# The mixes' copies and the output moved to ScalarE, the state's add and one multiply to GpSimd, and a cast moved earlier

### What does this kernel compute?

```python
    def _L3_ffn_ref(x, Wq_pk, pk_keys, Wq, keys_table, values_table, Wo):
        ...
            sim = jnp.einsum('pbnhd,pkhd->pbnhk', q, pk_keys)
            scores, idx = jax.lax.top_k(sim, PK_TOPK)
            ...
            score = (scores[0][..., :, None] + scores[1][..., None, :]).reshape(b, n, HEADS, PK_TOPK * PK_TOPK)
            final_scores, pk_idx = jax.lax.top_k(score, FINAL_TOPK)
            final_indices = jnp.take_along_axis(index, pk_idx, axis=-1)
            final_scores = jax.nn.softmax(final_scores, axis=-1)
        ...
        k = jnp.einsum('bnhk,bnhkd->bnhd', kv_scores, keys_table[ind])
        v = jnp.einsum('bnhk,bnhkd->bnhd', kv_scores, values_table[ind])
        sim = jnp.einsum('bihd,bjhd->bhij', q, k)
        sim = jnp.where(causal, sim, neg)
        attn = jax.nn.softmax(sim, axis=-1)
        out = jnp.einsum('bhij,bjhd->bhid', attn, v)
        out = out.transpose(0, 2, 1, 3).reshape(b, n, HEADS * DIM)
        return out @ Wo
```

### What does the change do?

The three copies that lay out the mixes and the scaling of the attention's output go from VectorE to ScalarE, which does the output in four pieces, one for each sequence. The add of the output to the state goes to GpSimd, behind its 16 gathers. The cast of the places stands at p = 4 and no longer at p = 6. The multiply of the compared places by the candidates' row numbers goes to GpSimd, between its sum of rows and its gathers, and the reduction on VectorE that follows it stands at p = 9 and no longer at p = 8. New semaphores carry the hand-overs. The first unit's front and the last unit's back, not shown, are changed alike.

```diff
--- before.py
+++ after.py
@@ -1847,31 +1847,39 @@
         m = self.m
         at = slice(8 * second, 8 * second + 8)
         self.link(v, v.max_index(m.places[:, at], m.v16[:, DENSE, at], (m.cand2 if second else m.cand)[:, DENSE, :]))
-
-    def dve_chosen_rows(self, v, k, part):
-        m, s = self.m, self.s
-        if part == 0:
+        if second:
             self.link(v, v.tensor_copy(m.places32[:], m.places[:]))
-            self.link(v, v.tensor_tensor(m.chosen[:], spread(m.order[:], 1, TOPK), spread(m.places32[:], 2, CANDIDATES),
-                                         ALU.is_equal))
-        else:
-            self.link(v, v.tensor_tensor(m.chosen[:], m.chosen[:], spread(m.row_numbers[:], 1, TOPK), ALU.mult))
-            if m.backs:
-
-                v.wait_ge(s["rows_scaled"], TOPK * k)
-            self.link(v, v.tensor_reduce(m.rows32[:], m.chosen[:], AX.X, ALU.add))
-            v.tensor_copy(m.rows[:], m.rows32[:]).then_inc(s["rows_chosen"], 1)
+
+    def dve_compare(self, v, k):
+        m, s = self.m, self.s
+        v.tensor_tensor(m.chosen[:], spread(m.order[:], 1, TOPK), spread(m.places32[:], 2, CANDIDATES),
+                        ALU.is_equal).then_inc(s["places_known"], 1)
+
+    def pool_compare(self, pool, k):
+
+        m, s = self.m, self.s
+        pool.wait_ge(s["places_known"], k)
+        pool.tensor_tensor(m.chosen[:], m.chosen[:], spread(m.row_numbers[:], 1, TOPK), ALU.mult).then_inc(s["rows_compared"], 1)
+
+    def dve_chosen_rows(self, v, k):
+        m, s = self.m, self.s
+        v.wait_ge(s["rows_compared"], k)
+        if m.backs:
+
+            v.wait_ge(s["rows_scaled"], TOPK * k)
+        self.link(v, v.tensor_reduce(m.rows32[:], m.chosen[:], AX.X, ALU.add))
+        v.tensor_copy(m.rows[:], m.rows32[:]).then_inc(s["rows_chosen"], 1)
 
     def dve_row_weights(self, v, k):
         m, s = self.m, self.s
         if m.backs:
             v.wait_ge(s["rows_scaled"], TOPK * k)
-        v.tensor_scalar(m.row_weights[:], m.e16[:, DENSE, :], m.sum16[:, DENSE:DENSE + 1], None, ALU.mult).then_inc(s["rows_chosen"], 1)
+        v.tensor_scalar(m.row_weights[:], m.e16[:, DENSE, :], m.sum16[:, DENSE:DENSE + 1], None, ALU.mult).then_inc(s["rows_weighted"], 1)
 
     def pool_gather(self, pool, u, place):
 
         m, s = self.m, self.s
-        pool.wait_ge(s["rows_chosen"], 2 * u + 1)
+        pool.wait_ge(s["rows_chosen"], u + 1)
         if u:
 
             pool.wait_ge(s["rows_summed"], u)
@@ -1884,7 +1892,7 @@
     def act_scale_rows(self, a, u, first):
         m, s = self.m, self.s
         if u:
-            a.wait_ge(s["rows_chosen"], 2 * u)
+            a.wait_ge(s["rows_weighted"], u)
         for r in (first, first + 1):
             if u:
                 a.wait_ge(s[f"row_{r}_gathered"], 16 * u)
@@ -1950,14 +1958,17 @@
         for x in range(2):
             last = v.scalar_tensor_tensor(by_part[:, x, :, 1, :], scores[:, x], SCORE_MIN, by_part[:, x, :, 0, :], ALU.max,
                                           ALU.subtract)
-        self.link(v, last)
-
-    def dve_mixes(self, v):
-        m, s = self.m, self.s
+        last.then_inc(s["two_mixes_split"], 1)
+
+    def act_more_mixes(self, a, k):
+        m, s = self.m, self.s
+        a.wait_ge(s["two_mixes_split"], k)
+        if k > 1:
+            a.wait_ge(s["mixes_in_psum"], 2 * (k - 1))
         dense = slice(0, DENSE)
-        v.tensor_copy(m.split16[:, 2:4, dense, 0:KEYS], m.split16[:, 0:2, dense, 0:KEYS])
-        v.tensor_copy(m.split16[:, 2, dense, KEYS:2 * KEYS], m.split16[:, 1, dense, KEYS:2 * KEYS])
-        v.tensor_copy(m.split16[:, 3, dense, KEYS:2 * KEYS], m.split16[:, 0, dense, KEYS:2 * KEYS]).then_inc(s["scores_split"], 1)
+        a.copy(m.split16[:, 2:4, dense, 0:KEYS], m.split16[:, 0:2, dense, 0:KEYS])
+        a.copy(m.split16[:, 2, dense, KEYS:2 * KEYS], m.split16[:, 1, dense, KEYS:2 * KEYS])
+        a.copy(m.split16[:, 3, dense, KEYS:2 * KEYS], m.split16[:, 0, dense, KEYS:2 * KEYS]).then_inc(s["scores_split"], 1)
 
     def dve_factor(self, v, k):
 
@@ -1986,16 +1997,29 @@
         self.link(v, v.tensor_reduce(m.amax[:], m.msk[:].rearrange("p (b t) -> p b t", b=GS), AX.X, ALU.max))
         v.tensor_scalar(m.amax[:], m.amax[:], -F ** -0.5, None, ALU.mult).then_inc(s["attn_max"], 1)
 
-    def dve_out(self, v, k, group):
+    def dve_inverse(self, v, k):
         m, s = self.m, self.s
         v.wait_ge(s["attn_exp"], GS * k)
-        self.link(v, v.reciprocal(m.arec[:], m.asum[:]))
-        v.wait_ge(s["out"], k)
-        v.tensor_tensor(m.outw[:], m.ps[:, 7, 0:GS * F].rearrange("p (b f) -> p b f", b=GS),
-                        spread(m.arec[:], 2, F), ALU.mult).then_inc(s["out_added"], 1)
-        v.wait_ge(s["out_added"], k)
+        if k > 1:
+            v.wait_ge(s["out_added"], k - 1)
+        v.reciprocal(m.arec[:], m.asum[:]).then_inc(s["attn_inverse"], 1)
+
+    def act_out(self, a, k):
+        m, s = self.m, self.s
+        a.wait_ge(s["out"], k)
+        a.wait_ge(s["attn_inverse"], k)
+        if k > 1:
+            a.wait_ge(s["state_added"], k - 1)
+        for b in range(GS):
+            last = a.activation(m.outw[:, b, :], m.ps[:, 7, b * F:(b + 1) * F], ACT.Copy, scale=m.arec[:, b:b + 1])
+        last.then_inc(s["out_added"], 1)
+
+    def pool_state(self, pool, k, group):
+        m, s = self.m, self.s
+        pool.wait_ge(s["out_added"], k)
         state = m.h_all[:, bass.ts(group, GS * F)]
-        self.link(v, v.tensor_tensor(state, state, m.outw[:].rearrange("p b f -> p (b f)"), ALU.add))
+        pool.tensor_tensor(state, state, m.outw[:].rearrange("p b f -> p (b f)"), ALU.add).then_inc(s["state_added"], 1)
+        pool.wait_ge(s["state_added"], k)
 
 
 def first_front(nc, m, lay):
...
@@ -2156,8 +2181,12 @@
                         lay.act_scores(a, k, u % 2)
                     if p in (7, 8):
                         lay.act_attention(a, k, p - 7)
+                    if p == 9:
+                        lay.act_more_mixes(a, k)
                     if p == 11:
                         lay.act_probs(a, k)
+                    if p == 13:
+                        lay.act_out(a, k)
                     if p in (12, 14):
                         lay.act_mixes(a, k, other, int(p == 14))
                     if p == 15:
@@ -2169,7 +2198,9 @@
                 other = (u + 1) % 2
                 lay.pool_front(pool, u + 1, (j * UNITS + u + 2) % groups)
                 lay.pool_sum_rows(pool, u)
+                lay.pool_compare(pool, u + 1)
                 lay.pool_gather(pool, u, other)
+                lay.pool_state(pool, u + 1, (j * UNITS + (u + groups - 1)) % groups)
             lay.pool_end(pool, UNITS)
 
         @block.vector
@@ -2198,14 +2229,14 @@
                     if p == 6:
                         lay.dve_attention_max(v, k)
                         lay.dve_less_threshold(v, other)
-                        lay.dve_chosen_rows(v, k, 0)
+                        lay.dve_compare(v, k)
                     if p == 7:
                         lay.dve_split(v, k, other)
                     if p == 8:
-                        lay.dve_chosen_rows(v, k, 1)
-                        lay.dve_mixes(v)
                         lay.dve_factor(v, k)
                         lay.dve_row_weights(v, k)
+                    if p == 9:
+                        lay.dve_chosen_rows(v, k)
                     if p in (9, 10):
                         lay.dve_first8(v, k, u % 2, p - 9)
                     if p == 12:
@@ -2213,7 +2244,7 @@
                     if p in (11, 12):
                         lay.dve_strike8(v, u % 2, p - 11)
                     if p == 13:
-                        lay.dve_out(v, k, (j * UNITS + (u + groups - 1)) % groups)
+                        lay.dve_inverse(v, k)
                     if p in (14, 15):
                         lay.dve_second8(v, p - 14)
                     if p == 15:
```

More of the change, by code:

```diff
@@ L1573 @@
              "probs_turned", "probs_copied", "out", "out_added", "dve", "output_weights", "rows_chosen", "rows_summed",
-             "rows_sum_turned", "rows_added", "rows_scaled") + tuple(f"row_{r}_gathered" for r in range(TOPK))
+             "rows_sum_turned", "rows_added", "rows_scaled", "two_mixes_split", "attn_inverse", "state_added", "places_known", "rows_compared", "rows_weighted") + tuple(f"row_{r}_gathered" for r in range(TOPK))
     def __init__(self, m, groups, heads):
@@ L1849, in dve_places @@
         self.link(v, v.max_index(m.places[:, at], m.v16[:, DENSE, at], (m.cand2 if second else m.cand)[:, DENSE, :]))
-    def dve_chosen_rows(self, v, k, part):
+        if second:
+            self.link(v, v.tensor_copy(m.places32[:], m.places[:]))
+    def dve_compare(self, v, k):
         m, s = self.m, self.s
-        if part == 0:
-            self.link(v, v.tensor_copy(m.places32[:], m.places[:]))
-            self.link(v, v.tensor_tensor(m.chosen[:], spread(m.order[:], 1, TOPK), spread(m.places32[:], 2, CANDIDATES),
```

(21 more changed lines are left out.)

### What did one profiled run look like?

The page is one execution under the profiler, slowest core; times in us unless marked ns, Lnnn a source line. Parts: engine busy times, 40 slices in busy tenths (PEclk is TensorE's granted clock), DMA queues, the critical chain, the costliest instruction groups (busy, mean ns, idle before and its releaser), DMA issues. The chain is left out here.

```text
span 4307.8 us, 58111 instructions
## 1 busy us (share of the span) xinstructions
PE 3562.9 (83%) x17882; PEld 2189.1 (51%) x17882; DVE 3417.1 (79%) x10431; ACT 2207.4 (51%) x4733; POOL 1482.9 (34%) x1565
## 2 busy tenths in 40 slices
PE   3687979898989888588888788888788887888886
PEld 2455555555555554355555455555455554555554
DVE  5475766667575755799999899998889998999996
ACT  3234343433434341466666566665556665666664
POOL 0000000000000000466555555656455565555654
PEclk9888979798988888799999999999999999999998
DMA  4000000000000000111111111111111111111112
GB/s 119 6 1 7 1 7 1 7 1 7 1 7 7 1 7 14 36 54 33 51 31 29 53 31 30 53 33 32 47 32 31 50 33 34 46 32 33 54 31 35
DMA packets 56666, 120.35 MB, mean 28 GB/s; under 512 B 27520, under 2 KB 35968, under 8 KB 53888
## 3 DMA queue, kind: packets, MB, share of 16 engines
q0 software_dynamic: 33280, 68.22, 6.5%
q1 hardware_dynamic: 22896, 46.15, 3.6%
q10 hardware_dynamic: 144, 1.82, 0.1%
HBM read 115.06 MB, written 1.05 MB: 27 GB/s over the span
## 5 line engine op out<-in xcount | busy, mean ns | idle before, releaser
L1652 PE MATMUL ps<-wts,table 128*128 128x384 f32 x4096 | 1536.6, 499 | 0.0
L1726 ACT ACTIVATE exps<-ps,shift 128x768 f32<-128x768 f32 x1024 | 921.8, 900 | 970.6 <-PE ps L1638 945.0
L1881 POOL DMA_INDIRECT gathered<-table_rows_dram,rows x1040 | 993.3, 955 | 547.8 <-issue 295.9
L1770 DVE SCALAR_TENSOR_TENSOR wts<-ps,exps 128x768 f32<-128x768 f32 x1024 | 979.3, 956 | 187.3 <-DVE top L1793 55.3
L1652 PEld LDWEIGHTS ps<-wts,table 128*128 128x128 f32 x4096 | 773.9, 196 | 357.4 <-issue 31.4
L1638 PE MATMUL ps<-mixes,sel 128*128 128x384 f16 x2048 | 519.8, 337 | 338.1 <-DVE wts L1770 286.7
L2419 POOL IOTA order<- 128x54 int32 x1 | 0.2, 167 | 1715.4 <-PEq L2403 1715.4
L1904 POOL TENSOR_TENSOR gathered<-gathered 128x1024 f32<-128x1024 f32 (+2 forms) x192 | 337.8, 1759 | 487.2 <-ACT gathered L1892 477.2
L1090 PE MATMUL ps<-path,tree_w 128*128 128x512 f16 x2040 | 485.2, 389 | 1.7 <-ACT path L1216 1.1
L1638 PEld LDWEIGHTS ps<-mixes,sel 128*128 128x128 f16 x2048 | 168.0, 101 | 619.4 <-DVE wts L1770 430.1
L1892 ACT ACTIVATE gathered<-gathered,row_weights 128x128 f32<-128x128 f32 x1024 | 349.8, 392 | 0.0
(11 more groups left out here) (301 smaller groups left out, 5699.0 us busy)
## 6 DMA issues: line engine op xcount, KB each, us to landing
table<-table_dram SPq DMA_DIRECT2D x9, 2048.0 KB, 8.6
gathered<-table_rows_dram,rows POOLq DMA_INDIRECT x1040, 2.5
front<-head_dram SPq DMA_DIRECT2D x66, 128.0 KB, 2.1
path<-tree_w_dram SPq DMA_DIRECT2D x16, 512.0 KB, 8.4
room<-win_dram SPq DMA_DIRECT2D x9, 640.0 KB, 3.9
path<-wide_dram SPq DMA_DIRECT2D x1, 1920.0 KB, 12.1
packed<-pack_dram ACTq DMA_DIRECT2D x1, 1774.0 KB, 12.3
wo<-head_dram SPq DMA_DIRECT2D x64, 16.0 KB
```

The lines of the kernel that those rows point to most:

```text
L1652: pe.matmul(m.ps[:, 4 + u % 2, 0:NDENSE], m.table[:, table, c * 128:(c + 1) * 128], m.wts[:, (u * CHUNKS + c) % RING, :], start=c == 0, st ...
L1726: a.activation(m.exps[:, at, :], m.ps[:, at, 0:NDENSE], ACT.Exp, bias=m.shift[:, 0:1]).then_inc(s["exp"], 1)
L1770: v.scalar_tensor_tensor(m.wts[:, at, :], m.ps[:, sums, 0:NDENSE], 0.0, m.exps[:, sums, :], ALU.is_ge, ALU.mult).then_inc(s["weights"], 1)
L1881: pool.indirect_dma_start(m.gathered[:, place, r, :], None, m.dram["table_rows"], bass.IndirectOffsetOnAxis(m.rows[:, r:r + 1], 0)).then_i ...
```

### How long did it take before?

| what | value |
|---|---|
| time, median of 3 | 4315.14 us (4309.9 to 4321.13) |
| the profiled execution: time, span | 4309.56 us, 4307.8 us |
| busy over the whole span | PE 83%, VectorE 79%, ScalarE 51%, GpSimd 34% |
| busy of 500 us, 3100 to 3600 | PE 425.0, VectorE 460.8, ScalarE 312.0, GpSimd 292.7 |
| granted TensorE clock there | 0.97 |
| one unit there (from one sum of rows to the next) | 38.4 us |
| ScalarE, two scalings of 128 columns one behind the other | 0.68 us |

### Did it help?

Slower: a run takes 1.4% more time than it did.

The changed kernel takes 4373.97 us (median of 4, 4369.86 to 4384.78) against 4314.97 us: 59 us more, a ratio of 1.014 with a 95% interval of 1.012 to 1.016. It is slower by 1.4%.

What follows compares the result with a forecast made beforehand. VectorE was taken to pace the 64 units: some 4 us a unit came off it, much came back, leaving 0.2 to 1.2, likeliest 0.5, times 64 is 32 us, giving 4283; predicted 4280 us, between 4215 and 4332.

Steps and rivals of the forecast that it cites:

- VectorE paces the units, with TensorE close behind: In the 64 units of about 38.4 us, VectorE is the fullest engine, busy some 90%, TensorE about 84%.
- The cast's 2.2 us are a wait for GpSimd's first add, and two pairs earlier it would cost 0.2: VectorE's 16-column cast of the places seems to wait for GpSimd's add; moved to where GpSimd is idle, 2.2 becomes 0.2 us.
- 0.8 to 1.9 us a unit by the tenth weights: Gain expected on VectorE by a unit's tenth weights, if GpSimd's multiply doesn't hold up the small scaling of the row weights.
- The multiply on GpSimd would cost VectorE nothing but a later start of the reduction: Multiply of 864 columns behind GpSimd's adds, some 2.1 us: the reduction starts at 3209.0 where it started at 3208.98.
- The output over ScalarE holds up the 14th weights by 1.1 us and TensorE by 0.7: ScalarE's four output pieces, about 1.0 us, delay the next exponential, so the 14th weights lose 1.1 us, TensorE's factor spreading 0.7.
- The three copies save 0.4 us: Taking the three copies off VectorE in each unit removes about 0.4 us of pipelined time.
- The case for the other side, 4330 us: Split falls under GpSimd's second add, row weights under its multiply; both gains go, ScalarE's 1.1 us detour less 0.85 remains; slower 0.15.

### Why was the prediction wrong?

With GpSimd's first add cut from 1024 columns to 64 and nothing else touched, the subtraction of the threshold fell from 2.54 to 0.50 us and the kernel from 4374 to 4235. With that subtraction and the compare moved ahead of the adds, the kernel took 4202, less than the kernel before, with the rest of the change in place.

Taken as what an instruction lasts above its own undisturbed duration, the waits in a unit were 2.7 us before (the cast 1.98, the split 0.69) and 4.7 in the changed kernel (the subtraction 2.19, the compare 0.95, the split 1.54). That gave back 2.0 of the 2.6 us of instructions taken off VectorE. The output's detour over ScalarE did the rest: VectorE stood idle for 4.7 us in a unit where it was 3.5, nearly all of the growth in front of the 14th weights.

The Trainium skill says the same of instructions with two inputs in "SBUF — State Buffer", section "Who interferes with whom": the two engines share a pair of ports, and "A DVE instruction with two SBUF inputs contends with a GpSimd instruction that reads SBUF". By that rule the traces agree: the subtraction took 2.54 us behind the add and 0.35 ahead of it, while a VectorE reduction, with one input, kept its 0.68 us in the middle of the add, as did the weights, which have one of their two inputs in PSUM, the matmuls' memory, at 0.94 to 0.96.

In what follows the weights of a unit are numbered 0 to 15, as the places are.

- **VectorE paces the units, with TensorE close behind.** Right. When the waits of the subtraction and the compare went, a unit came down from 39.17 to 36.55 us. VectorE then still stood idle in three places of a unit, in front of the 4th, 14th and 15th weights, for 0.75, 1.83 and 0.33 us, and started each time within 0.1 us of the end of ScalarE's exponential.
- **The cast's 2.2 us are a wait for GpSimd's first add, and two pairs earlier it would cost 0.2.** Right for the cast, which took 0.17 us. **The step that failed is to book those 2.0 us as gained, and with them 0.8 to 1.9 us a unit by the tenth weights.** From the 4th to the 10th weights the changed kernel took 0.30 us more, not less. The wait goes with the add, not with the cast. Before, the subtraction of the threshold was issued 0.17 us ahead of the add and the cast behind it caught the wait. With the cast gone to p = 4, that step grew by 0.21 us, VectorE came later against the add, and the subtraction was issued 0.03 us behind it. It took 2.54 us for 0.35, and the compare behind it 2.00 for 1.06. With the cast moved alone, the kernel took 4343.7 us against 4318.0: 26 us slower, where 2.0 us a unit had been counted as taken off VectorE.
- **The multiply on GpSimd would cost VectorE nothing but a later start of the reduction.** Its duration was foreseen, 2.1 us for a measured 1.98, but not that it falls on the split. The step with the split, from the 7th to the 8th weights, went from 1.99 us without it to 3.53 with it, while 1.1 us left the two steps behind. With the multiply back on VectorE the kernel took 4330.0 us, 44 less. The prediction did see this kind of trouble, but put it on the row weights, which took 0.23 us, and on the split only in the case for the other side, there by the second add.
- **The output over ScalarE holds up the 14th weights by 1.1 us and TensorE by 0.7.** Somewhat too much: the step from the 13th to the 14th weights grew by 0.89 us, and the next one gave 0.53 back, so 0.36 us a unit is lost. TensorE's spreading of the factors began 2.20 us behind the start of the 13th weights for 1.92. With the scaling back on VectorE the kernel took 4333.1 us, 41 less, of which 28 us are those two steps. The rest goes with a third of its units, in which the subtraction was again ahead of the add and took 0.35 us (2.52 in the others); they took 37.4 us, the others 39.4.
- **The three copies save 0.4 us.** Right: the step from the 8th to the 9th weights is 3.80 us with the copies on ScalarE and the multiply back on VectorE, and 4.23 in the kernel before.
- **The case for the other side, 4330 us, in which GpSimd's adds and multiply hold VectorE's split and row weights.** The right kind of mechanism, and too small: it let the gains up to the tenth weights come to nothing, where 0.30 us was lost, and the output cost 0.36 us a unit for its 0.25. The adds held the subtraction and the compare, which it didn't name.

The parts about add up: cast +0.43 us a unit, multiply +0.55, output +0.36, copies -0.43, which makes 0.91 against a measured 0.77. They were measured in different kernels and overlap, so these runs can't divide the loss further; the whole kernels give 26 us for the cast, 44 for the multiply and 41 for the output, more than the 59 between them. Times 64, 0.77 us is 49 of the 51 us by which the first to the last weights took longer; the remaining 8 of the 59 weren't traced to a part.

### What carries over to other kernels?

When a tiny instruction lasts as long as GpSimd's instruction beside it, the time may belong to that one; moving the victim can hand the wait to the next, as it did here. Look at what VectorE will issue next under GpSimd's adds, and put there what keeps its duration in the trace (a reduction, or work that reads PSUM), with the two-input work ahead of them. Work moved from VectorE to GpSimd is only off VectorE if nothing of VectorE stands against it.

### What did the runs show of the hardware that was not expected?

The wait goes by the order of two starts, and less than 0.1 us decides it: 0.03 or 0.08 us behind a 2.35 us add cost the subtraction 2.2 us, and 0.17 ahead cost it nothing. The other side pays then: in the kernel before, the compare was issued 0.01 us ahead of GpSimd's second add, of 512 columns, in every unit. The compare ran in its own 1.06 us and the add took 2.15, where it took 1.26 in the changed kernel. GpSimd's groups of the kernel before and then of the changed kernel, 2600 to 4150 us:

```profile
L1904 POOL TENSOR_TENSOR gathered<-gathered 128x512 f32<-128x512 f32 x40 | 85.9, 2148 | 3.1
```

```profile
L1912 POOL TENSOR_TENSOR gathered<-gathered 128x512 f32<-128x512 f32 x39 | 49.2, 1263 | 3.0
```

Even a scaling of 4 columns waits for the end of the add: with the subtraction and the compare moved ahead of the adds, it took 1.06 us for its own 0.17.
